# Four half-batch passes with 128-row cells, one common order for tiles and shared expert, and later result sums between the attention maxima

**Trace summary.** The page is one execution under the profiler, slowest core; times in us unless marked ns, Lnnn a source line. Parts: engine busy times, 40 slices in busy tenths (PEclk is TensorE's granted clock), DMA queues, the critical chain, the costliest instruction groups (busy, mean ns, idle before and its releaser), DMA issues.

```text
span 1005.3 us, 13954 instructions
## 1 busy us (share of the span) xinstructions
PE 748.7 (74%) x4418; PEld 438.3 (44%) x4418; DVE 568.0 (57%) x1162; ACT 518.2 (52%) x877; POOL 460.7 (46%) x600
## 2 busy tenths in 40 slices
PE   3457879888805888888887888878867468988860
PEld 2324458877702333333333332332213336878760
DVE  6344234343345788898897897756924424434324
ACT  4342114444402688888888886765754312444430
POOL 8456535655652224242425244562361720655660
PEclk9999879999955699999999998876977879999995
DMA  8212122222150000000000000100110111222218
GB/s 236 91 60 68 41 74 74 82 80 79 46 168 0 1 7 18 7 19 7 19 7 18 8 19 24 40 18 22 30 42 18 62 56 48 77 78 75 86 40 250
DMA packets 69519, 55.13 MB, mean 55 GB/s; under 512 B 12828, under 2 KB 62751, under 8 KB 69446
## 3 DMA queue, kind: packets, MB, share of 16 engines
q1 hardware_dynamic: 60358, 36.38, 12.8%
q0 software_dynamic: 9088, 17.86, 4.9%
HBM read 29.14 MB, written 24.53 MB: 53 GB/s over the span
## 4 chain that ended last, share of the span: by engine, by line
PE 56%; DVE 13%; ACT 9%; issue 9%; POOL 6%; another core or an unknown queue 3%; DMA 2%; SPq 1%; DVEq 0%; POOLq 0%; ACTq 0%
PE psum L714 11%; PE psum L674 8%; PE psum L649 7%; DVE neg_max L1158 7%; PE psum L620 7%; PE psum L625 7%; ACT probs L832 6%; PE psum L685 4%; PE psum L511 3%; PE psum L596 2%; PE psum L541 2%; PE psum L606 2%; PE psum L593 2%; ACT zrow L757 1%
## 5 line engine op out<-in xcount | busy, mean ns | idle before, releaser
L1158 DVE TENSOR_REDUCE neg_max<-psum 128x1 f32<-128x512 f32 x512 | 333.5, 684 | 83.0 <-PE psum L685 69.7
L832 ACT ACTIVATE probs<-psum 128x1024 f32<-128x1024 f32 x256 | 255.6, 1025 | 87.6 <-PE psum L674 68.6
L685 PE MATMUL psum<-k_stack,q_parts 32*128 32x512 f32 x512 | 137.5, 531 | 33.4 <-DVE neg_max L1158 31.1
L1251 POOL DMA_INDIRECT slot_rows<-zrow,slot x128 | 128.3, 1002 | 72.7 <-issue 34.0
L674 PE MATMUL psum<-q_full,k_stack 32*128 32x512 f32 x512 | 129.3, 510 | 37.5 <-ACT probs L832 23.7
L1114 DVE TENSOR_TENSOR work<-work,psum 128x512 f32<-128x512 f32 x110 | 74.3, 686 | 141.2 <-PE psum L625 42.9
L714 PE MATMUL psum<-probs,v_pad 128*32 128x512 f32 x1024 | 148.4, 655 | 0.1
L674 PEld LDWEIGHTS psum<-q_full,k_stack 32*128 32x128 f32 x512 | 50.2, 193 | 180.4 <-ACT probs L832 100.1
L1258 POOL DMA_INDIRECT result_rows<-yrow,zslot x80 | 79.1, 989 | 99.9 <-ACT yrow L808 77.3
L793 ACT ACTIVATE work<-psum 128x512 f32<-128x512 f32 x110 | 65.6, 597 | 96.9 <-PE psum L593 46.6
L620 PE MATMUL psum<-zslot_T,w_now 128*128 128x256 f32 x312 | 83.3, 390 | 27.9 <-DVE w_now L1139 27.9
(11 more groups left out here) (183 smaller groups left out, 948.8 us busy)
## 6 DMA issues: line engine op xcount, KB each, us to landing
zrow<-result_rows SPq DMA_DIRECT2D x32, 256.0 KB, 4.8
zslot<-slot_rows SPq DMA_DIRECT2D x40, 144.0 KB
probs<-slot_rows SPq DMA_DIRECT2D x38, 144.0 KB
slot_rows<-padrow SPq DMA_DIRECT2D x17, 144.0 KB, 3.0
x<-in_x SPq DMA_DIRECT2D x8, 256.0 KB, 4.2
slot_rows<-zrow,slot POOLq DMA_INDIRECT x128
acc<-acc SPq DMA_DIRECT2D x64, 32.0 KB
acc<-recip SPq DMA_DIRECT2D x32, 64.0 KB
```

The lines of the kernel that those rows point to most:

```text
L685: mm(bank(M_BANK[m % 3]), q_parts[rows, u % 2, qt * P:(qt + 1) * P], k_stack[rows, u % HI, :], start=True, stop=True).then_inc(m_filled, 1)
L832: nc.scalar.activation(probs[:, k % PRING, 2 * jp:2 * jp + 2, :], psum[:, b:b + 2, :], ACT.Exp, scale=float(DH) ** -0.5).then_inc(s_freed, 1)
L1158: reduce(neg_max[:, u % 2, qt, j:j + 1], bank(M_BANK[m % 3]), AX.X, ALU.max, negate=True).then_inc(m_freed, 1)
L1251: nc.gpsimd.indirect_dma_start(d["zd"], bass.IndirectOffsetOnAxis(ap=slot[:, k, tau:tau + 1], axis=0), zrow[:, k, tau, :], None).then_inc( ...
```

**Old kernel.**

| what | value |
|---|---|
| time, median of 3 | 1001.55 us (996.89 to 1004.99) |
| profiled execution: its own time, its span | 1007.14 us, 1005.3 us |
| busy: TensorE, VectorE, ScalarE, GpSimd | 748.7, 568.0, 518.2, 460.7 us |
| chain that ended last: TensorE, VectorE, ScalarE, issue | 56%, 13%, 9%, 9% |
| weight copies on VectorE, 128x768 | 78 of 630 ns |
| products on VectorE, 128x512 | 110 of 686 ns |
| maxima on VectorE, 128x512 | 512 of 684 ns |
| indirect DMAs issued by GpSimd: token rows, results | 128 of 1002 ns, 156 of about 990 ns |

**Reference program.**

```python
def _swiglu(x, wg, wu, wd):
    return silu(x @ wg) * (x @ wu) @ wd

def ffn(x):                                  # x: 4096 x 128
    xn = layernorm(x) * ln_scale + ln_bias
    probs = softmax(xn @ gate_w.T)           # 8 experts
    p, idx = top_k(probs, 2); p = p / (p.sum() + EPS)
    w = sum(p[..., None] * onehot(idx))
    out = _swiglu(x, sWg, sWu, sWd)          # inner width 256
    for e in range(8):
        out = out + w[:, e:e+1] * _swiglu(x, Wg[e], Wu[e], Wd[e])
    return out

x = x + 0.5 * ffn(_layernorm(x))
x = x + attn(_layernorm(x), keys, values)    # 16 heads of 8, 512 keys
x = x + 0.5 * ffn(_layernorm(x))
```

**Change tried.** Each phase is now two passes of four groups (2048 tokens) with a table, a DRAM region and slots of its own. A tile is two cells of 128 slots, and each cell has its own expert, so gate, up and down are computed and the weights copied cell by cell: 40 cells or 20 tiles a pass, 80 tiles in all where 78 were. Gate and up weights have two buffers (`w_gu`), down weights two (`w_down`). Shared halves and tiles stand in one order (`step`, `steps`, `with_halves`): eight halves, then tiles of the first pass with the other halves between them, then the tiles of the second pass. The scatters and the table of the second pass are spread over the tiles of the first. Results of groups 0 to 3 are loaded and added during the second pass; in the first phase those of groups 4 to 7 are added by VectorE between the maxima of attention (`CB`), and in the second phase groups 0 to 3 are added and stored while tiles still run (`CF`). In the last phase twelve halves run before the tiles, with the routing of the last groups between them.

```diff
--- before.py
+++ after.py
-TILE = 256
-BLK = TILE // P
-NT = (2 * NTOK + NE * (TILE - 1)) // TILE
-CAP = NTOK + TILE
...
+CELL = 128
+BLK = 2
+PASSES = 4
+PG = NG // 2
+PTOK = PG * GTOK
+NC = -(-((2 * PTOK + NE * (CELL - 1)) // CELL) // BLK) * BLK
+NT = NC // BLK
+CAP = PTOK + CELL
...
-BATCHES = tuple((ph, groups) for ph, of in enumerate((((0, 1), (2, 3), (4, 5), (6, 7)), ((0, 1, 2), (3, 4), (5, 6), (7,))))
-                for groups in of)
...
+BATCHES = ((0, (0, 1)), (0, (2, 3)), (1, (4, 5)), (1, (6, 7)),
+           (2, (0, 1)), (2, (2, 3)), (3, (4,)), (3, (5, 6)), (3, (7,)))
...
-        w_now = sb("w_now", [P, 3, WCOLS])
+        w_gu = sb("w_gu", [P, 2, BLK, 2 * INTER])
+        w_down = sb("w_down", [P, 2, BLK, 2 * H])
         zrow = sb("zrow", [P, 2, NG * GT, ROW])
...
+        def step(what, last, beside=()):
+            out = [("GU", what)]
+            if what[0] == "T" and what[1] % (2 * NT) + 2 < 2 * NT:
+                out += [("TU", what[1] + 2)]
+            out += [("PR", what)] + down(last)
+            if what[0] == "T":
+                out += [("WG", what[1] + 2)] if what[1] % (2 * NT) + 2 < 2 * NT else []
+                out += [("WD", what[1] + 1)] if what[1] % (2 * NT) + 1 < 2 * NT else []
+            return out + list(beside)
+
+        def down(what):
+            return [("DN", what)] if what and (what[0] == "T" or what[2] % 2) else []
+
+        def steps(order, beside, last=None):
 
             out = []
-            for k in range(k0, k1):
-                out += [("GU", k), ("PR", k)]
-                if k % 2 and k > 1:
-                    out += [("DS", k // 2 - 1), ("AS", k // 2 - 1)]
+            for what in order:
+                out += step(what, last, beside.get(what, ()))
+                last = what
             return out
+
+        def first_tiles(ph):
+            G = 2 * NT * ph
+            return [("WG", G), ("WG", G + 1), ("WD", G), ("TU", G), ("TU", G + 1)]
+
+        def halves(ph, k0, k1):
+            return [("H", ph, k) for k in range(k0, k1)]
+
+        def tiles(G0, G1):
+            return [("T", G) for G in range(G0, G1)]
 
...
+        def tabulate_of(q, count):
+            return [("TB", q)] * count
+
+        def with_halves(ph, k, G0, G1):
+
+            out = []
+            for G in range(G0, G1):
+                out += tiles(G, G + 1)
+                if (G - G0) % 2 and k < HALVES:
+                    out += halves(ph, k, k + 2)
+                    k += 2
+            assert k == HALVES
+            return out
+
...
-        for n in range(PER_PHASE):
...
         first += [("IDS",)]
-        for n in range(PER_PHASE):
-            first += (spread_z(n) if n else []) + turns(n) + route_of(n, R0) + [("EX", n), ("POS", n)] + route_of(n, R1) + scatters(n)
-            first += [("CNT", 0), ("TAB", 0), ("KEYS",)] if n == PER_PHASE - 1 else []
-        first += shared(0, 2 * NG) + [("DS", NG - 1), ("AS", NG - 1)]
+        for n in range(FIRST_BATCHES):
+            first += (spread_z(n) if n else []) + turns(n) + route_of(n, R0) + [("EX", n), ("POS", n)] + route_of(n, R1)
+            first += scatters(n) if n == 0 else [("CNT", 0), ("KEYS",)] if n == 1 else []
+        first += [("KV",)] + tabulate_of(0, TB) + scatters(1) + [("CNT", 1)]
+        split = [("KS", 0), ("KS", 1), ("KS", 2), ("KW", 0), ("KW", 1)]
+        sc, tb = scatters(2) + scatters(3), tabulate_of(1, TB)
+        EARLY = 8
+        first += steps(halves(0, 0, EARLY), {("H", 0, k): split[k - 1:k] + (sc[k - 4:k - 3] if k >= 4 else []) for k in range(1, EARLY)})
+        sc = sc[4:]
+        first += first_tiles(0)
+        beside = {("T", G): sc[G:G + 1] + tb[2 * G:2 * G + 2] for G in range(2 * NT)}
+        for G, evs in ((NT + 7, [("CB", 0)]), (NT + 8, [("CB", 1)] + [("MOM", 0, t) for t in range(GT)] + [("LN", 0)]), (NT + 9, [("CB", 2)]),
+                       (NT + 10, [("CB", 3)]), (NT + 11, [("Z", 0)]), (NT + 13, [("YT", 0)]), (NT + 15, [("PROJ", 0)]), (NT + 16, [("PROJ", 1)])):
+            beside["T", G] += evs
+        first += steps(with_halves(0, EARLY, 0, NT) + tiles(NT, 2 * NT), beside, ("H", 0, EARLY - 1)) + down(("T", 2 * NT - 1))
 
...
             k = fill(behind_m, 4 * (k + 2), route_of(n, R1)) // 4
+            if n + 1 == FIRST_OF[3]:
+                at_end[k].append(("CNT", 2))
+                fill(behind_m, 4 * (k + 1), tabulate_of(2, TB))
             for ev in scatters(n):
                 k = quiet(k + 1)
                 (at_end[k] if k < NK else late).append(ev)
+        for g in range(PG, NG):
+            for half in range(2):
+                fill(behind_m, 4 * (2 * GT + 4 * (g - PG) + 2 * half) + 3, [("CB", g, half)])
...
-        attention = [("CB", 0)] + [("MOM", 0, t) for t in range(GT)] + [("LN", 0), ("Z", 0), ("YT", 0), ("PROJ", 0), ("PROJ", 1)]
-        attention += [("CB", g) for g in range(1, NG)]
+        attention = []
         attention += maxima(0) + maxima(1) + maxima(2) + maxima(3) + [("MT", 0), ("PROJ", 2)] + maxima(4) + maxima(5)
         attention += [e for k in range(NG * PER_GROUP) for e in step_events(k)]
         attention += [("AV", NG * PER_GROUP - n) for n in range(AV_LAG, 0, -1)] + [("EVAC", 2 * NG - 1)]
 
         m, n = len(BATCHES) - 2, len(BATCHES) - 1
         second = late + [("BR", m), ("BR2", m)] + spread_z(m) + turns(m, False) + [("RECIP", NG - 1)] + route_of(m, R0) + [("EX", m)] + [("BD", 1, g) for g in BATCHES[m][1]]
-        second += [("GU", 0), ("GU", 1), ("POS", m)] + route_of(m, R1) + [("POST", NG - 1), ("PR", 0)]
-        second += moments(1, BATCHES[n][1]) + variance_of(n) + [("BR", n), ("BR2", n), ("PR", 1)] + scatters(m) + shared(2, 4) + spread_z(n) + turns(n)
-        second += route_of(n, R0) + [("EX", n), ("POS", n), ("CNT", 1)] + route_of(n, R1) + scatters(n) + [("TAB", 1)]
-        second += shared(4, 2 * NG) + [("DS", NG - 1), ("AS", NG - 1)]
+        second += [("POS", m)]
+        chain = {("H", 1, 0): route_of(m, R1) + scatters(m)[:4], ("H", 1, 7): [("POST", NG - 1)] + moments(1, BATCHES[n][1]) + variance_of(n) + [("BR", n), ("BR2", n)] + scatters(m)[4:],
+                 ("H", 1, 9): spread_z(n) + turns(n), ("H", 1, 11): route_of(n, R0) + [("EX", n), ("POS", n)] + route_of(n, R1) + [("CNT", 3)]}
+        second += steps(halves(1, 0, 12), chain) + first_tiles(1)
+        sc, tb = scatters(n), tabulate_of(3, TB)
+        beside = {("T", 2 * NT + G): sc[G:G + 1] + tb[2 * G:2 * G + 2] for G in range(2 * NT)}
+        for g in range(PG):
+            beside["T", 3 * NT + 7 + g] += [("CF", g)]
+        second += steps(with_halves(1, 12, 2 * NT, 3 * NT) + tiles(3 * NT, 4 * NT), beside, ("H", 1, 11)) + down(("T", 4 * NT - 1))
+        second += [("CF", g) for g in range(PG, NG)]
         events = first + attention + second
...
+            def load_tiles(q, n0, n1):
+                for n in range(n0, n1):
+                    G = q * NT + n
+                    if n == 0:
+                        sp.wait_ge(padded[q], NE * 16)
+                        sp.wait_ge(in_pad, 32)
+                        sp.wait_ge(dispatched[q], LANDED)
+                    if G == 0:
+                        sp.wait_ge(v_padded, HI)
+                        sp.wait_ge(wq_split, 1)
+                    elif G == 2 * NT:
+                        sp.wait_ge(up_ready, step_of["H", 1, 9] + 1)
+                        sp.wait_ge(av_done, NK)
+                    if G >= ZRING:
+                        sp.wait_ge(slot_out[G % YRING], landed(G - ZRING))
+                    for b in range(BLK):
+                        at = sp.value_load(table[0:1, q % 2, 0, BLK * n + b:BLK * n + b + 1], min_val=0, max_val=2 * REGION - CELL)
+                        sp.dma_start(slots_of(G)[:, b, :], d["zd"][bass.ds(at, CELL)]).then_inc(slot_in[G % ZRING], 16)
+
+            def results_landed(q):
+                for G in range((q + 1) * NT - YRING, (q + 1) * NT):
+                    sp.wait_ge(slot_out[G % YRING], landed(G))
...
+            for ph in range(2):
+                if ph:
+                    for g in range(NG - 1):
+                        place(g)
+                pad(2 * ph)
+                if ph:
+                    place(NG - 1)
+                load_tiles(2 * ph, 0, NT)
+                pad(2 * ph + 1)
+                load_tiles(2 * ph + 1, 0, ZRING)
+                results_landed(2 * ph)
+                for g in range(PG):
+                    load_results(g)
+                load_tiles(2 * ph + 1, ZRING, NT)
+                if ph:
+                    for g in range(PG):
+                        store(g)
+                results_landed(2 * ph + 1)
+                for g in range(PG, NG):
+                    load_results(g)
+            for g in range(PG, NG):
+                store(g)
             sp.wait_ge(stored, 16 * NB)
...
+                if k >= 2:
+                    pe.wait_ge(silu_ready, k - 1)
+                if what[0] == "H":
```

(143 more changed lines are left out.)

480 lines of the change are left out of this document (203 added, 277 removed).

**Outcome.** Slower: a run takes 0.88% more time than it did.

The changed kernel takes 1010.77 us (median of 37 runs, 1003.07 to 1018.30) where the kernel before takes 1004.99 us (37 runs): a ratio of 1.0088, 95% interval 1.0066 to 1.0110. It is slower by just under 1%, and the profiled executions (spans 1005.3 and 1013.7 us) show where the time lies. The page of the changed kernel: busy time of the engines, the engines on the chain that ended last, and two groups of instructions (busy us, mean ns, idle time before them).

What follows compares the result with a forecast made beforehand. The prediction took TensorE to set the pace inside the tile runs and to stand idle between the stages, where the change acts. Savings of 69 us less 26 us added make 43 us off: 955 us, range 925 to 990 us.

Steps and rivals of the forecast that it cites:

- the last tile's gate product to the first maximum: Tiles to attention, first phase: results for the first group now land and are processed during the second pass; 33 us off.
- the end: Last window and the time behind it, without matmuls: half of the results loaded and stored earlier; 9 us off.
- The wait of 18.7 us among the shared halves of the second phase: Second phase: a wait beside a run of scatters, which the new order spreads out; 12 us off.
- The 15 us ahead of the first tile: Before the first gate product: eight halves held back and half of the scatters needed cut a 21 us wait by 15.
- the term for stalls: In the tiles: VectorE's weight copies double but still fit into 3.2 us; 3 us added for stalls.
- the 26 us for what the change adds: Added costs: two more tiles 6 us, cell-wise products 12, sums between the maxima 5, stalls 3.
- cell-wise products: Gate products as eight of 128 columns: 0.1 to 0.2 us more a tile, 12 us at 80 tiles.
- the way to the other side: In tiles: four GpSimd DMAs and late VectorE make 4.1 us a tile, 1015 us; slower by over 1% 0.09.
- a tile's product and copies: VectorE in each tile: a product of 0.69 us and twice 0.63 us of copies fit into 3.2 us.
- The sums between the maxima: Sums of results placed between the maxima of attention: some 5 us added.
- 69 less 26 us: Whole kernel: 69 us taken off between the stages less 26 us added, or 43 us off, giving 955 us.

**Why the prediction was wrong.**

The prediction was 955 us, with a range of 925 to 990 us; the kernel takes 1010.8 us, 0.9% more than before. **The main cause: what the shared halves and the boundaries between the stages gained, some 80 us, was given back inside the runs of tiles, which take 76 us more, and the largest part found is that the scatters of a phase's second pass were put beside the tiles of its first.** Four indirect DMAs of about 1.28 us for each of those tiles hold up not GpSimd alone but every engine. With these scatters taken out from beside the tiles, the time from the third tile to the last fell from 181.1 to 156.4 us in the first phase and from 150.0 to 144.2 in the second, 30 us together. With 24 such DMAs added beside 12 tiles that had none, these tiles took 61.6 us instead of 43.7 and the kernel 20 us more.

- **The gains came out, one of them by luck.** From the last tile's gate product to the first maximum it is 7.6 us instead of 36.9 (33 us forecast, 29 measured), and the end is 8.4 us shorter (9 forecast). The wait of 18.7 us among the shared halves of the second phase shrank to 7.2 (12 forecast). The 15 us ahead of the first tile were taken from a wait of 21 us that wasn't one: TensorE was busy for 14.5 of them, nearly all with shared halves. The halves ahead of that tile did waste less, 3 us instead of 17, so the size was right and the place wrong.
- **The step that failed is the term for stalls, 3 us, in the 26 us for what the change adds.** It took GpSimd's scatters to cost the tiles beside them nothing, and VectorE's product and copies to fit into a tile of 3.2 us. Against the old pace of 3.29 us a tile, with the halves between them at 2.75 us, the runs of tiles lost 43 us in the first phase and 25 us in the second, 68 us in all, where stalls and cell-wise products were given 15.
- **GpSimd.** The prediction named it, as the way to the other side: a tile of 4.1 us, a time of 1015 us. Both came close: a tile took 4.4 and 3.9 us on average in the two phases. But a time over 1% slower got a chance of 0.09 only, and this way reckoned with GpSimd's and VectorE's own time, not with a hold-up of all engines. Among the first tiles of the changed kernel, two tiles and two halves alternate, and such a cycle took 14 to 17 us; with the scatters out of it 11 to 12 us, with VectorE's copies halved still 15 to 17 us. Putting the scatters in one run ahead of the tiles is no cure: they then cost 23 us in one place, and the first phase took as long as before that edit (220 us, 219). The kernel before had shown the effect: its wait of 18.7 us lay on the last twelve of a run of 22 scatters.
- **VectorE.** The prediction put a tile's product and copies at 1.95 us, twice the copy of the kernel before. The copies are four, each with a register load of its own, and start about 0.76 us apart whatever their size: 3.34 us from product to product, more than TensorE's 2.9 us. In a kernel that leaves out the second cell's own weights and so makes one copy of each kind a tile, undisturbed tiles fell from 3.2 to 3.6 us to 2.9 us, and the stretches with halves and tiles by 15 us together. It rules the quiet tiles, not the cycles with scatters.
- **The change of passes.** The prediction had no term for it. The second pass's padding rows were written only after the last load of the first pass, and the first rows were loaded behind them: a gap of 10 us in each phase. With the padding rows six tiles earlier these gaps went. Part of one came back at the tile behind the moved padding rows, 7.1 us in the second phase, and the two stretches with halves and tiles were 12.5 us shorter.
- **TensorE's cell-wise products** cost little: 1.06 us for eight of 128 columns where four of 256 take 1.03. Gate and up together make that 0.06 us a tile, 5 us for 80 tiles (12 forecast), and tiles are 2.9 us apart where VectorE and GpSimd leave them alone; the kernel before has 2.84.
- **The sums between the maxima**, results that VectorE now adds during attention, cost less than could be told apart (5 us forecast). VectorE is busy for 14 us more from the first maximum to the second phase, 365 us instead of 351. The profile of the changed kernel shows a stretch 12 us longer, but six other runs with the same attention code took 456 to 464 us, and the kernel before 459. The stretch is longer where the granted clock of TensorE was lower: 0.87 in the changed kernel's profile, 0.90 in the kernel before, 0.89 to 0.91 in the six others. What lowered it is not shown.
- **The sum itself** had a slip that decides nothing: 69 less 26 us off 1001.55 gives 958.6 us, not 955.

The three causes together explain most of the loss: with the padding rows early, the scatters ahead of the tiles and one copy of each kind a tile, the tiles behind the third took 282 us in the two phases instead of 331, where the old pace gives 265. They overlap: the early padding rows and the single copy brought 12.5 and 15 us of the stretches with halves and tiles alone and 20.5 us together. Faster tiles bring result DMAs in unbroken runs, and the early padding rows then hold back the loads of an earlier tile. Two things remain open: the last 17 us, and why a run of indirect DMAs slows the other engines' instruction issue. The runs show when that happens, not through what.

**What to carry to other kernels.**

Filling a wait with work from another stage is worth the wait only if the engine that takes the work has room in that stage: count every engine per step there, GpSimd's DMAs (1.28 us each here) and VectorE's register loads included, and not the busy time of the copies alone. When passes are halved, ask what each pass needs once (table, padding, first loads) and whether it is issued before the last loads of the pass ahead. A long wait in the trace before may be the work of a neighbour that the change moves next to the critical stage. And a hole in the chain of waits is not idle time of the engine that one has in mind: its own timeline shows that.

**What the runs showed of the hardware.**

- Runs of indirect DMAs from GpSimd, issued every 1.28 us, slow all other engines. In a run of eight TensorE issued one product every 0.72 us instead of 0.11 in the middle of a group without waits, and VectorE and ScalarE started nothing for 5 to 6 us. A run of twelve cost VectorE 10.4 us, and a run of 25 left it idle for 26.4 us. Behind runs of six VectorE waits too: it stood idle for 3.8 us in the tiles of the kernel before. The Trainium skill, "SBUF — State Buffer", section "SBUF: two separate sides", says that TensorE, ScalarE and VectorE's own ports never wait on anyone and that only the port pair of VectorE and GpSimd is shared. The hold-up here takes TensorE and ScalarE too, so by that section it is not that sharing.
- GpSimd's row of an indirect DMA is not its end. A result DMA whose row on GpSimd was 1.05 us long was followed on the chain by 3.44 us of DMA (187.04 and 188.39 us). The Trainium skill, "Perfetto Trace Analysis", section "DMA Instruction — SWDGE (GPSIMD)", says that the profiler's end is that of writing the descriptors and not of the data; the trace agrees.
- A register load ahead of a copy costs VectorE's sequencer 0.30 us, and what follows it brings the spacing of copies to 0.76 to 0.78 us, whether they move 256 or 512 columns.
